# Convolution stage: x of the third and following samples loaded from ScalarE's queue instead of SyncE's

## The edit

For samples 2 to 31, the load of x is issued by ScalarE, at the end of its four `x_high` of the sample in front. SyncE no longer waits for `conv_mm` ahead of its stores. ScalarE has no wait of its own at the issue: each `x_high(n + 1, g)` has waited for group g of the convolution of sample n, so after the fourth the buffer is free.

```diff
@@ -217,9 +217,6 @@
             load_crow(0)
             load_crow(1)
             for n in range(N):
-                if n + 2 < N:
-                    sp.wait_ge(conv_mm, GROUPS * (n + 1))
-                    load_x(sp, a, xb, x_in, n + 2)
                 if n and n % 2 == 0:
                     store_sums(n // 2 - 1)
                 sp.wait_ge(conv_out, GROUPS * (n + 1))
@@ -492,6 +489,8 @@
                 if n + 1 < N:
                     for g in range(GROUPS):
                         x_high(n + 1, g)
+                if n + 2 < N:
+                    load_x(act, a, xb, x_in, n + 2)
                 if n == 0:
                     act.wait_ge(mlp_mm, 2)
                     act.activation(h2[:, :], ps[4][:, 0:N], ACT.Gelu, bias=b1[:, 0:1]).then_inc(mlp_act, 1)
```

## The computation

```python
def _L0_cond_ref(x, c, weight, c_weight, bias):
    N, C_IN, L = (32, 128, 2048)
    C_OUT, K, GROUPS = (128, 9, 4)
    out = lax.conv_general_dilated(x, weight, window_strides=(1,), padding=[(4, 4)],
        dimension_numbers=('NCH', 'OIH', 'NCH'), feature_group_count=GROUPS)
    ctx = jnp.einsum('nd,od->no', c, c_weight)
    return out + ctx[:, :, None] + bias[None, :, None]
...
x = x + _L0_ffn_ref(_L0_cond_ref(x, ...), ...)     # kernel 2048 x 2048, LoRA
x = x + _L1_ffn_ref(_L1_cond_ref(x, ...), ...)
```

## Baseline

| | |
|---|---|
| time, median of 3 runs | 2584.12 us (2580.46 to 2584.82) |
| profiled execution, its own time | 2580.2 us |
| its span | 2578.5 us |
| mean granted clock of TensorE | 0.975 |
| busy share of the span: PE / DVE / ACT / POOL | 96% / 72% / 41% / 21% |
| 0 to 120 us: PE busy, clock, DMA share, GB/s | 81.14 us, 0.79, 0.67, 221 |
| 120 to 240 us | 110.19 us, 0.92, 0.83, 281 |
| 240 to 360 us | 118.26 us, 1.00, 0.89, 329 |
| 360 to 480 us | 110.21 us, 0.99, 0.94, 356 |

### Profiler output for the unedited kernel

One profiled execution on the slowest core, in us unless ns is written; L12 is line 12 of the kernel. 1 busy time (PEld: TensorE's weight loads), 2 busy tenths in 40 slices (PEclk: granted clock), 3 DMA queues, 4 the chain that ended last, 5 costly groups with the idle time before them and its releaser, 6 DMA issues. The chain is left out here.

```text
span 2578.5 us, 36654 instructions
## 1 busy us (share of the span) xinstructions
PE 2468.0 (96%) x13455; PEld 2144.6 (83%) x13455; DVE 1858.7 (72%) x2763; ACT 1064.9 (41%) x1477; POOL 529.5 (21%) x880
## 2 busy tenths in 40 slices
PE   5899999799999999999999999999969999999998
PEld 5779999788878888888888888888849999999997
DVE  4466999676786776777868768668667776677666
ACT  2233434343544544443534434434434434343433
POOL 0010443143544644542002011011010000000000
PEclk8789999899999999999999999999979999999999
DMA  5787999777886987987769678777664444444442
GB/s 197 224 277 266 360 377 380 270 272 237 272 302 226 333 283 250 317 273 259 276 219 301 242 230 289 249 233 274 211 231 152 163 146 152 174 162 147 149 176 114
DMA packets 194248, 623.11 MB, mean 242 GB/s; under 512 B 27176, under 2 KB 37904, under 8 KB 180272
## 3 DMA queue, kind: packets, MB, share of 16 engines
q1 hardware_dynamic: 139248, 412.35, 46.4%
q0 software_dynamic: 41056, 142.03, 16.4%
q10 hardware_dynamic: 13824, 67.12, 6.4%
HBM read 434.33 MB, written 186.55 MB: 241 GB/s over the span
## 5 line engine op out<-in xcount | busy, mean ns | idle before, releaser
L1168 PE MATMUL bank<-kh,proj_ah 128*128 128x512 f32 x1072 | 424.1, 396 | 0.5 <-DVE kl L1024 0.4
L1168 PE MATMUL bank<-kl,proj_ah 128*128 128x512 f32 x1072 | 423.9, 395 | 0.0
L1168 PE MATMUL bank<-kh,proj_al 128*128 128x512 f32 x1072 | 423.5, 395 | 0.0
L1330 PE MATMUL bank<-wts,att_zh 128*128 128x288 f32 x2048 | 363.2, 299 | 0.6 <-DVE att_zl L1515 0.6
L1330 PEld LDWEIGHTS bank<-wts,att_zh 128*128 128x128 f32 x2048 | 299.6, 189 | 3.5 <-DVE att_zl L1515 1.0
L1168 PE MATMUL bank<-kh,ah 128*128 128x512 f32 x720 | 282.5, 392 | 10.2 <-PEq L75 6.9
L1168 PE MATMUL bank<-kh,al 128*128 128x512 f32 x720 | 283.1, 393 | 0.0
L1168 PE MATMUL bank<-kl,ah 128*128 128x512 f32 x720 | 282.5, 392 | 0.0
L1024 DVE TENSOR_TENSOR kl<-kr,kh 128x1024 fp32r<-128x1024 f32 x220 | 270.3, 1235 | 1.1 <-ACT kh L949 0.6
L949 ACT ACTIVATE kh<-kr 128x1024 fp32r<-128x1024 f32 x220 | 224.9, 1046 | 51.8 <-DMA kr<-scr_kt 27.7
L1168 PEld LDWEIGHTS bank<-kh,proj_ah 128*128 128x128 f32 x1072 | 201.6, 188 | 50.1 <-DVE kl L1024 1.6
(11 more groups left out here) (248 smaller groups left out, 4930.4 us busy)
## 6 DMA issues: line engine op xcount, KB each, us to landing
proj_ar<-scr_ca SPq DMA_DIRECT2D x134, 512.0 KB, 5.2
kr<-scr_kt SPq DMA_DIRECT2D x124, 512.0 KB, 6.9
kr<-in_kernel SPq DMA_DIRECT2D x92, 512.0 KB, 5.4
ar<-scr_ca SPq DMA_DIRECT2D x88, 512.0 KB, 5.2
fr_xb<-in_xph SPq DMA_DIRECT2D x32, 1024.0 KB, 8.7
scr_ca<-fr_sums SPq DMA_DIRECT2D x16, 2048.0 KB, 13.0
scr_z<-proj_zo ACTq DMA_DIRECT2D x64, 512.0 KB, 4.5
att_yz<-scr_yz POOLq DMA_DIRECT2D x32, 1024.0 KB, 5.0
```

Of the source, the lines that this page charges most:

```text
L1168: mm = pe.matmul(out[:, :], lhs[s % NSLOT][:, kc, :], rhs[f % 2][:, kc, :], start=(ph in (0, 4, 5) and kc == 0 and lhs is a_hi_t and rhs i ...
L1330: mm = pe.matmul(u_ps[h][:, 0:HW], lhs[:, k, :], wts[:, k, w, h * HW:(h + 1) * HW], start=(k == 0 and lhs is zh and w == 0), stop=(k == KC ...
```

## Expected

TensorE was taken to set the convolution's pace. First half nothing or 1 us, ten later pairs about 0.5 us each, less 1 to 2 us of old waits: net +4 us on 2584.12, so 2588 us, range 2578 to 2602.

## Measured

New time over old: 1.0073, so slower.

The changed kernel took 2602.14 us (median, 2592.51 to 2607.19) against 2583.11 us (2577.07 to 2587.22) for the kernel before on the same chip: ratio 1.0073, 95% interval 1.0053 to 1.0093, so 0.7% slower. The profiled execution has a span of 2603.6 us against 2578.5 us. Its times are spread more widely than those of the kernel before.

A forecast was written before the change was run, and what follows sets the result against it.

The forecast's parts named there:

- Little to gain: In the convolution, TensorE waited only 18.1 us for a split sample, about all that faster loads could return.
- Slower through a chained issue: Where a sample landed late, the next load would start 4.7 us later, giving 1.1 us of new TensorE idle time.
- ScalarE must first finish its four splits: Before issuing x, ScalarE finishes four splits of the sample in front; where that landed early, this costs about 0.55 us.
- Leaving SyncE's queue helps x: x no longer stands behind the stores; the 12.8 us landing from 426.91 us shrinks towards the 8.7 us median.
- the sharing with the 2 MB store: Loads of x that were ahead of the 2 MB sums store now share with it; no size given.
- ScalarE pays the issue itself: Issuing x costs ScalarE about 0.55 us, mostly inside its idle time.
- TensorE wants the sample when the convolution in front ends: TensorE needs the sample at 450.84 us, where the convolution before ends; the first group would be ready at 451.9 us.
- New idle time of 0.5 us for each of ten pairs of samples: In the convolution's second half, ten pairs of samples each add about 0.5 us of new idle time.

## Looking back

### Why the direction was right and the size was wrong

The main cause: in the second half of the convolution the DMA engines are nearly full (share 1.01 and 1.00 from 300 to 420 us in the kernel before, 376 to 381 GB/s), so it matters which transfer is served first. The change put x into another queue than the large stores (ct, the convolved sample, and 2 MB of sums for each pair of samples), and it made each issue of x wait for the landing of the sample in front (the chain). In one queue with the stores, x went ahead of all that was issued after it. In a queue of its own it is served beside them: x of sample 14, issued together with the 2 MB sums store, landed after 14.7 us instead of 6.4 us. From 269 to 276 us the queues of SyncE, GpSimd and ScalarE moved 317, 314 and 312 packets, but 1.23, 1.04 and 0.64 MB, as the packets of x are 2 KB and those of the sums nearly 4 KB. So a 1 MB load in small packets is as long under way as a 2 MB store in large ones. The Trainium skill, DMA: Bandwidth & Descriptors, section "Queues, rings and completion order", says that each DMA engine takes turns between the queues that have work, packet by packet; the three equal counts agree with it.

With the stores in another queue than x and no chain, the kernel took 2591.9 us, 1.0043 (1.0030 to 1.0057). With everything left in SyncE's queue and only the chain added the ratio was 1.0013 (0.9998 to 1.0028). With both, which is the change, 1.0073 (1.0053 to 1.0093). With the chain kept but x and the large stores put back into one queue, on ScalarE, 1.0017 (1.0001 to 1.0033). So the separate queue is the larger part. An earlier start of the stores is not the cause: with SyncE's old wait put back into the changed kernel the loss stayed (1.0099, 1.0066 to 1.0131). With the sums store held back until x has landed, the even samples landed after 7.2 us, but the odd ones, which then met the store, after 13.0 us, and the kernel took 1.0122: the lateness goes where the store goes.

The two parts alone add up to 0.56%; whether the missing 0.17% comes from their meeting is within the noise of these ratios, but the trace shows such meetings: sample 22 was issued 2.8 us late because sample 21 landed late, and then took 14.5 us. The start of the first matmul of the next stage points the same way, in one execution of each kernel: 492.3 us before, 490.3 us with the chain alone, 501.3 us with two queues alone, 494.3 us with one queue and the chain, 514.8 us with the change. The kernel with SyncE's old wait, almost the same as the change, had 500.9 us in its fastest execution, so this too is not settled.

Step by step, as the prediction put it (its sum came to 2588 us, slower by 4 us, with a chance of 0.42 each for the same and for slower):

- Little to gain, since TensorE waited only 18.1 us for split samples: right, and nothing of it was gained. The wait became 39.5 us.
- Slower through a chained issue: right in kind. The last load started 22.5 us late, and from sample 12 on the issues were late by 11.3 us in sum. It was wrong to make the chain the main term: alone it cost 0.13%, with an interval that includes no change at all.
- ScalarE must first finish its four splits, so that an issue costs 0.55 us even where x landed early: wrong. In the profile after, the issue of x of sample 22 stands at 362.62 us, 0.01 us after the first of the four splits started and before the other three. It waits for the landing, not for the splits. Where x landed early it came 0.04 us after the convolution's end. So this term was zero.
- Leaving SyncE's queue helps x, landings shrink towards the median: this is the step that failed. It holds for the landing that the prediction looked at (12.8 us, sample 29, became 9.3 us), but the odd mean of samples 12 to 31 only went from 9.3 to 8.8 us, while the even one went from 9.6 to 11.4 us, with four loads of 13 us or more where there had been none. The prediction named the sharing with the 2 MB store in half a sentence and gave it no price.
- ScalarE pays the issue itself, mostly in idle time: right. VectorE's waits for ScalarE's high part of ct were 37.8 us up to 500 us, and 38.6 us before.
- TensorE wants the sample when the convolution in front ends: too lenient. VectorE takes the low part of the next sample in turn with its evictions, so it stops as soon as it has evicted the first group. When it waited for sample 22 it was idle for 4.50 us with three groups still to evict. Its waits for this went from 12.6 to 40.3 us. It was busy 57.6 of 60 us between 300 and 360 us in the kernel before, so it has nothing to catch up with.
- New idle time of 0.5 us for each of ten pairs of samples, net +4 us: mis-sized. TensorE's waits up to the next stage grew by 17.8 us, and its work was slower by 4.4 us, for which the sum had no term. In one convolution behind a wait of 3.57 us the granted clock fell to 0.50 for 3 us, and 10.7 us passed for what had taken 8.8 us. The measured time ended at the very top of the range, 2602.14 us against 2602 us: the direction came out right, but the loss came mostly from sharing, for which the sum had no term.

What stays open: the kernels with x in a separate queue vary more from one execution to the next (the one where SyncE kept its old wait ran from 2586 to 2612 us), so the share of each part is known to about 0.2% and not better. The profile of one execution doesn't show the average loss of such a kernel: that of the kernel with SyncE's old wait was its fastest, 2586.23 us, with a median of 2604.8 us. Why x of sample 14 began to move only after 265 us, at least 2.6 us after its issue, is open. So is why the place of the ct store's issue mattered with the chain and not without it. With x, sums and ct all issued by ScalarE, the ratio was 1.0070 with the ct store in front of the high part of ct and 1.0017 with it behind. In the kernels with x on SyncE and the stores on ScalarE it was 1.0044 and 1.0043. The 1.0070 came with short landings of x (8.0 us in the median), so late loads are not the only way to lose this time: there VectorE's waits for the high part of ct were 58.3 us, not 38.6 us.

### What to carry to other kernels

When the DMA engines are near full, as here, a queue is also an order of priority: a load that is urgent and stands ahead of large stores in one queue loses that place when it gets a queue of its own. Compare the packet sizes too: here the load's packets had 2 KB and the store's nearly 4 KB, so that equal turns gave the load about half the store's bytes. Look at the landings of single loads, and at what is issued within a few us of each, before moving one; a median of 9.3 us after 8.7 us hid a loss of 0.7%. When a load's issue moves to an engine that itself waits for the load in front, the two loads can no longer be under way together, and one late landing makes the next issue late. An engine that alternates between draining results and preparing the next input sets the deadline of that input, not the matmul behind it.

### What was not expected of the hardware

- A DMA issue on ScalarE does not wait for the activations in front of it to finish. It was recorded 0.01 us behind the start of an activation of 0.63 us, with three more still to run.
- Two transfers of 1 MB and 2 MB, issued 0.03 us apart on two queues, landed after 14.7 and 10.8 us: the smaller one last. The queues moved equal numbers of packets (317, 314 and 312 in 7 us), of 2 KB for the load and nearly 4 KB for the store. In one queue, 0.6 us apart, they took 6.4 and 13.3 us.
- Which engine issued the one queue made little difference, as long as the issue of the ct store did not stand in front of ScalarE's high part of ct: one queue on ScalarE for x and stores gave 1.0017 with the chain, one on SyncE 1.0013 with the chain. With the ct store in front it was 1.0070.
